# Linear attention of layer 0 in natural head rows, with one projection each for keys and queries and the gate weights loaded in the experts' stage

## The diff under test

Keys and queries of a sequence are projected once each, in the natural order of the 128 features. The one key tile serves all quartets; ScalarE writes four masked copies of the queries from one bank, by a scale and a bias that are zero outside a quartet. The values lie in rows with zeros around each head's 8 channels, so that the four quartets of a sequence add into one bank. The state adds up in a bank of its own and is copied with its off-diagonal blocks zeroed; it is multiplied at full width, once for all quartets. The normaliser comes from a running sum of the weighted keys over tokens (GpSimd's product, VectorE's scan), a product with the queries on GpSimd and a TensorE product with a block matrix. ScalarE weighs the keys for the state. `mo_wgu`'s tile holds some of these tiles, and its load moves to the experts' stage.

Cut to its core. The lines that go are in the kernel printed above, and of most hunks only the new lines are shown:

```diff
-loaded_first = [name for name in dram if name not in EXPERTS_ONLY]
+loaded_first = [name for name in dram if name not in EXPERTS_ONLY + LOADED_WITH_EXPERTS]
...
+pool.memset(W["mo_wgu"][:, 0:len(PAIR) * NT * HG * HEAD_ROW], 0.0)
+for rows in spare:
+    pool.memset(rows[:], 0.0)
...
+before_experts = W["mo_wgu"]
...
+of_seq = NT * HG * HEAD_ROW
+l0_vz = [before(of_seq * q, of_seq).rearrange("p (t r) -> p t r", t=NT) for q in PAIR]
+l0_vn = [before(of_seq * q, of_seq).rearrange("p (t j r) -> p t j r", t=NT, j=HG)[:, :, :, 0:P].rearrange(
+    "p t j (g c) -> p t g j c", c=LAT)[:, :, :, :, 0:DH] for q in PAIR]
+l0_k = [before(2 * of_seq + T * q, T) for q in PAIR]
+l0_cum = [before(2 * of_seq + 2 * T + 2 * T * q, 2 * T).rearrange("p (s t) -> p s t", s=2) for q in PAIR]
 l0_q4 = [cut(q, 2048, HG, T) for q in PAIR]
 l0_kcs = [cut(q, 4096, NT, 2, P) for q in PAIR]
+l0_inv = [cut(q, 4096, T) for q in PAIR]
...
+l0_st = [cut(q, 6144, NT - 1, 2 * P).rearrange("p c (s d) -> p c s d", s=2) for q in PAIR]
...
 for g in range(GROUPS):
     sp.dma_start(ex_wd[g], dram["mo_wd2"][:, g]).then_inc(sg["e_wd"], 16)
+    sp.dma_start(W["mo_wgu"][:, NE1 * P * g:NE1 * P * (g + 1)],
+                 dram["mo_wgu"][:, NE1 * P * g:NE1 * P * (g + 1)]).then_inc(sg["e_wgu"], 16)
...
+    pool.tensor_tensor(l0_cum[q], l0_k[q].unsqueeze(1).broadcast_to([P, 2, T]),
+                       W["l0_cs_feat"], ALU.mult).then_inc(sg["l0_kc"], 1)
+    pool.wait_ge(sg["l0_q"], q + 1)
+    pool.tensor_tensor(l0_qcs[q], l0_q[q].unsqueeze(1).broadcast_to([P, 2, T]),
+                       W["l0_cs_feat"], ALU.mult).then_inc(sg["l0_qcs"], 1)
 for m in range(2 * QUARTETS):
+    if m in (4, 8):
+        q = m // 4 - 1
+        pool.wait_ge(sg["l0_summed"], 2 * (q + 1))
+        pool.wait_ge(sg["l0_qcs"], q + 1)
+        pool.tensor_tensor(l0_cum[q], l0_cum[q], l0_qcs[q],
+                           ALU.mult).then_inc(sg["l0_weights"], 1)
     pool.wait_ge(sg["l0_probt"], m + 1)
     send_rows(pool, sg, (m,))
...
+def take_keys_values(q):
     for half in range(2):
         dve.wait_ge(sg["l0_kv_mm"], 2 * q + half + 1)
+        if half == 0:
+            dve.wait_ge(sg["l0_turn"], q + 1)
+        kv = bank[KV_BANK[q][half]].rearrange("p (t d) -> p t d", t=2)
         bias = W["l0_bkv"].unsqueeze(1)
         dve.tensor_tensor(B[q][:, 2 * half:2 * half + 2], kv[:, :, 0:D],
...
+def take_state(q, c):
+    dve.wait_ge(sg[f"l0_state_mm{q}"], c + 1)
+    dve.tensor_tensor(l0_st[q][:, c], bank[6 + q][:, 0:2 * P].rearrange("p (s c) -> p s c", s=2),
+                      W["l0_diag"].unsqueeze(1).broadcast_to([P, 2, P]),
+                      ALU.mult).then_inc(sg[f"l0_state_taken{q}"], 1)
+def sum_keys(q):
+    dve.wait_ge(sg["l0_kc"], q + 1)
+    for s in range(2):
+        dve.tensor_tensor_scan(l0_cum[q][:, s], l0_cum[q][:, s], W["l0_none"], 0.0, ALU.add,
+                               ALU.add).then_inc(sg["l0_summed"], 1)
+def divide(q):
+    dve.wait_ge(sg["l0_inverse"], q + 1)
+    dve.wait_ge(sg["l0_av"], HG * (q + 1))
+    dve.tensor_tensor(l0_y[q], bank[OUT_BANK[q]], l0_inv[q], ALU.mult).then_inc(sg["l0_ctx"], 1)
+for q in PAIR:
+    take_keys_values(q)
+for c in range(QUARTETS):
+    weigh_lags(2 * c)
+    weigh_lags(2 * c + 1)
+    if c in SUM_AT:
+        sum_keys(SUM_AT.index(c))
+    if c in STATE_AT:
+        take_state(*STATE_AT[c])
+    if c == HG + 1:
+        divide(0)
+for q in PAIR:
+    i = dve.tensor_tensor(HR[q][:], A[q][:], W["l0_bo"].unsqueeze(1).broadcast_to([P, NT, D]),
+                          ALU.add)
+done(i)
+divide(1)
...
+def take_key_rows(q):
+    act.wait_ge(sg["l0_k_mm"], q + 1)
+    act.activation(l0_k[q], bank[5], ACT.Relu, bias=W["l0_rows"][:, 0:1]).then_inc(sg["l0_k"], 1)
+def take_query_rows(q):
     act.wait_ge(sg["l0_q_mm"], q + 1)
+    for j in range(HG):
+        act.activation(l0_q4[q][:, j], bank[4], ACT.Relu, bias=W["l0_rows"][:, 2 + j:3 + j],
+                       scale=W["l0_rows"][:, 2 + HG + j:3 + HG + j]).then_inc(sg["l0_q4"], 1)
+    act.activation(l0_q[q], bank[4], ACT.Relu, bias=W["l0_rows"][:, 1:2]).then_inc(sg["l0_q"], 1)
+def weigh_keys(q):
+    act.wait_ge(sg["l0_kv"], 2 * (q + 1))
+    for t in range(NT):
+        for s in range(2):
+            i = act.activation(l0_kcs[q][:, t, s], B[q][:, t], ACT.Relu,
+                               scale=W["l0_cs_tok"][:, s, t:t + 1])
+    i.then_inc(sg["l0_kcs"], 1)
+def invert(q):
+    act.wait_ge(sg["l0_norm_mm"], q + 1)
+    act.activation(l0_inv[q], bank[6 + q], ACT.Ln, bias=W["l0_eps"][:, 0:1]
                    ).then_inc(sg["l0_log"], 1)
+    act.wait_ge(sg["l0_log"], q + 1)
+    act.activation(l0_inv[q], l0_inv[q], ACT.Exp, scale=-1.0).then_inc(sg["l0_inverse"], 1)
+take_key_rows(0)
+take_query_rows(0)
+take_key_rows(1)
+weigh_keys(0)
+take_query_rows(1)
+weigh_keys(1)
+for q in PAIR:
+    invert(q)
...
+def key_rows(q):
     pe.wait_ge(sg["l0_f"], q + 1)
+    if q:
+        pe.wait_ge(sg["l0_k"], q)
+    pe.matmul(bank[5], W["l0_wqkv"][:, D:2 * D], F[q][:, PAD:], start=True,
+              stop=True).then_inc(sg["l0_k_mm"], 1)
+def query_rows(q):
+    if q:
+        pe.wait_ge(sg["l0_q"], q)
+    pe.matmul(bank[4], W["l0_wqkv"][:, 0:D], F[q][:, PAD:], start=True,
               stop=True).then_inc(sg["l0_q_mm"], 1)
+def keys_values(q):
+    pe.wait_ge(sg["l0_f"], q + 1)
     for half in range(2):
         for u in range(2):
             t = 2 * half + u
+            i = pe.matmul(bank[KV_BANK[q][half]][:, u * 2 * D:(u + 1) * 2 * D],
                           F[q][:, PAD + t * P:PAD + (t + 1) * P], W["l0_wqkv"][:, D:3 * D],
                           start=True, stop=True)
         i.then_inc(sg["l0_kv_mm"], 1)
...
 tok = slice(P * c, P * (c + 1))
 for e in range(2):
     r = rows_of(2 * half + e)
-    i = pe.matmul(twin[n % 2][:, e, tok], l0_k4[q][r, j, tok], l0_q4[q][r, j, tok],
+    i = pe.matmul(twin[n % 2][:, e, tok], l0_k[q][r, tok], l0_q4[q][r, j, tok],
...
+def state(q, c):
+    if c == 0:
+        pe.wait_ge(sg["l0_kcs"], q + 1)
+        pe.wait_ge(sg["l0_kv"], 4)
+    else:
+        pe.wait_ge(sg[f"l0_state_taken{q}"], c)
+    for s in range(2):
+        i = pe.matmul(bank[6 + q][:, s * P:(s + 1) * P], l0_kcs[q][:, c, s], l0_vn[q][:, c],
+                      start=(c == 0 and s == 0), stop=True, skip_group_check=True)
+    i.then_inc(sg[f"l0_state_mm{q}"], 1)
 def values(c4):
     q, j = divmod(c4, HG)
     pe.wait_ge(sg["l0_probt"], 2 * c4 + 2)
+    if j == 0:
+        pe.wait_ge(sg["l0_k"], 2)
+        pe.wait_ge(sg["l0_q"], q + 1)
+    into = bank[OUT_BANK[q]]
     for c in range(NT):
         tok = slice(P * c, P * (c + 1))
         for g in range(HG):
+            at = P * j + LAT * g
+            i = pe.matmul(into[rows_of(g), tok], l0_vz[q][:, c, at:at + LAT],
+                          l0_pt[(2 * c4 + g // 2) % len(l0_pt)][:, g % 2, tok],
+                          start=(c == 0 and j == 0), stop=(j == HG - 1), skip_group_check=True)
+    if j == HG - 1:
+        pe.wait_ge(sg[f"l0_state_taken{q}"], NT - 1)
+        pe.wait_ge(sg["l0_qcs"], q + 1)
+        for c in range(1, NT):
+            tok = slice(P * c, P * (c + 1))
+            for s in range(2):
+                i = pe.matmul(into[:, tok], l0_st[q][:, c - 1, s], l0_qcs[q][:, s, tok],
+                              start=False, stop=True, skip_group_check=True)
     i.then_inc(sg["l0_av"], 1)
...
+def norms(q):
+    pe.wait_ge(sg["l0_weights"], q + 1)
+    pe.wait_ge(sg[f"l0_state_taken{q}"], NT - 1)
+    for s in range(2):
+        i = pe.matmul(bank[6 + q], W["l0_diag"], l0_cum[q][:, s], start=(s == 0), stop=(s == 1))
+    i.then_inc(sg["l0_norm_mm"], 1)
+key_rows(0)
+query_rows(0)
+keys_values(0)
+keys_values(1)
+key_rows(1)
+for c4 in range(QUARTETS + 1):
     if c4 < QUARTETS:
         scores(2 * c4)
         if c4 == 0:
+            query_rows(1)
         scores(2 * c4 + 1)
+    if c4 in STATE_AT:
+        state(*STATE_AT[c4])
+    if c4 >= 1:
         values(c4 - 1)
+    if c4 in (HG, QUARTETS - 1):
+        norms(c4 // (QUARTETS - 1))
+for q in PAIR:
+    pe.wait_ge(sg["l0_ctx"], q + 1)
     for t in range(NT):
+        i = pe.matmul(pb3(q, 1)[:, t], l0_y[q][:, t * P:(t + 1) * P], W["l0_wo"], start=True,
+                      stop=True)
...
-STATE_BANK = ((4, 5, 4), (6, 7, 5))
-ROWS_BANK = ((1, 5), (6, 7))
+KV_BANK = ((2, 3), (6, 7))
+OUT_BANK = (5, 4)
+SUM_AT = (0, 3)
+STATE_AT = {0: (0, 0), 1: (0, 1), 2: (0, 2), 4: (1, 0), 5: (1, 1), 6: (1, 2)}
```

More of the change, by code:

```diff
@@ L77, in program @@
         F = pair_sb("f", [P, PAD + T])
-        VA = pair_sb("va", [P, NT * H * (DH + 1) + 24])
+        spare = [sb(f"spare{i}", [P, HG, D]) for i in range(3)]
         MV = pair_sb("mv", [P, NT, 2])
@@ L189, in _, with before @@
                                   ).then_inc(setup["fronts_clear"], 16)
-        l0_k4 = [cut(q, 0, HG, T) for q in PAIR]
+        before_experts = W["mo_wgu"]
+        def before(at, n):
+            return before_experts[:, at:at + n]
+        of_seq = NT * HG * HEAD_ROW
```

(108 more changed lines are left out.)

74 lines of the change are left out of this document (12 added, 62 removed).

## What the kernel has to compute

```python
q_prime, k_prime = jax.nn.relu(q), jax.nn.relu(k)
q_cos, q_sin = q_prime * cos_w, q_prime * sin_w      # weights by position
k_cos, k_sin = k_prime * cos_w, k_prime * sin_w
kv_cos_cumsum = jnp.cumsum(jnp.einsum('bhld,bhle->bhlde', k_cos, v), axis=2)
context_cos = jnp.einsum('bhld,bhlde->bhle', q_cos, kv_cos_cumsum)
...                                                  # and the same with sin
context = context_cos + context_sin
norm = (jnp.einsum('bhld,bhld->bhl', q_cos, jnp.cumsum(k_cos, axis=2))
        + jnp.einsum('bhld,bhld->bhl', q_sin, jnp.cumsum(k_sin, axis=2)))
output = context / (norm[..., None] + EPS)
return output.transpose(0, 2, 1, 3).reshape(b, l, e) @ out_w + out_b
```

## The kernel as it stood

| what | value |
|---|---|
| three runs, us | 5996.2, 6033.78, 6043.12; median 6033.78 |
| profiled execution | span 6032.4 us; its own time is not listed apart |
| TensorE matmuls busy | 4713.6 us, 78% |
| VectorE, ScalarE, GpSimd busy | 3697.0, 1851.2, 2161.3 us |
| DMA | 146.71 MB, 24 GB/s in the mean |

### Its profile

How to read it: one execution, slowest core, us unless ns; L and a number is a source line. 1 busy time by engine, 2 the same in 40 slices (tenths; PEclk the granted TensorE clock), 3 DMA queues, 4 the chain that set the end, 5 groups by cost and what they waited for, 6 DMA issues and landing times. The chain is left out here.

```text
span 6032.4 us, 97232 instructions
## 1 busy us (share of the span) xinstructions
PE 4713.6 (78%) x37160; PEld 2735.5 (45%) x37160; DVE 3697.0 (61%) x11081; ACT 1851.2 (31%) x2829; POOL 2161.3 (36%) x2704
## 2 busy tenths in 40 slices
PE   5979797979797979595877868778687786877772
PEld 3444445444444444363443544535435444354442
DVE  3646464646464646364768567686686766857765
ACT  2333343334333334242323224132331322412320
POOL 1323232323232222444525236153361443614525
PEclk9989898989898989797888888888888888888886
DMA  4000000000000000372000000000000000000000
GB/s 146 6 18 6 18 6 18 6 18 6 18 6 18 6 18 6 112 232 74 4 15 13 8 20 4 15 14 6 18 6 12 18 5 17 8 9 20 3 15 5
DMA packets 141914, 146.71 MB, mean 24 GB/s; under 512 B 31256, under 2 KB 126042, under 8 KB 141042
## 3 DMA queue, kind: packets, MB, share of 16 engines
q1 hardware_dynamic: 114274, 93.48, 5.3%
q0 software_dynamic: 18432, 37.79, 2.2%
q10 hardware_dynamic: 8736, 8.91, 0.5%
HBM read 69.64 MB, written 62.59 MB: 22 GB/s over the span
## 5 line engine op out<-in xcount | busy, mean ns | idle before, releaser
L792 DVE CUSTOM_DVE_ANT_0 twin<-twin,w_mask_row 128x512 f32<-128x512 f32 (+3 forms) x2048 | 951.0, 521 | 329.7 <-PE twin L1761 328.3
L1761 PE MATMUL twin<-arena 32*128 32x128 f32 (+3 forms) x4096 | 799.4, 517 | 39.6 <-DMA arena<-hres 16.8
L1779 PE MATMUL twin<-arena 32*128 32x128 f32 (+3 forms) x4096 | 784.2, 499 | 35.3 <-DVE arena L792 33.9
L1707 PE MATMUL twin<-w_ident_b 128*128 128x512 bf16 x1536 | 454.9, 450 | 383.7 <-DVE mv L752 157.9
L1435 ACT ACTIVATE arena<-twin 128x768 f32<-128x768 f32 (+1 forms) x544 | 479.3, 881 | 691.6 <-PE twin L1790 387.5
L1779 PEld LDWEIGHTS twin<-arena 32*128 32x128 f32 x4096 | 342.8, 195 | 471.7 <-issue 283.3
L695 POOL TENSOR_SCALAR ve<-mv 128x4 f32<-128x4 f32 x128 | 27.7, 216 | 1467.8 <-DVE mv L752 1467.2
L321 POOL DMA_INDIRECT got<-sorted_y,back x288 | 281.1, 976 | 539.6 <-ACT ring L1641 289.0
L1707 PEld LDWEIGHTS twin<-w_ident_b 128*128 128x128 bf16 x1536 | 157.7, 112 | 651.5 <-DVE mv L752 180.6
L313 POOL DMA_INDIRECT sorted_x<-got,w_mo_first_slots x288 | 282.4, 981 | 467.5 <-DVE ring L866 302.2
L1761 PEld LDWEIGHTS twin<-arena 32*128 32x128 f32 x4096 | 353.6, 204 | 196.8 <-issue 109.2
(11 more groups left out here) (440 smaller groups left out, 10008.1 us busy)
## 6 DMA issues: line engine op xcount, KB each, us to landing
sorted_y<-arena SPq DMA_DIRECT2D x96, 256.0 KB, 2.8
sorted_x<-zeros ACTq DMA_DIRECT2D x2, 4096.0 KB, 19.9
a<-sorted_x SPq DMA_DIRECT2D x64, 128.0 KB
b<-sorted_x SPq DMA_DIRECT2D x64, 128.0 KB, 2.5
hres<-sorted_x SPq DMA_DIRECT2D x64, 128.0 KB
sorted_x<-got,w_mo_first_slots POOLq DMA_INDIRECT x288
got<-sorted_y,back POOLq DMA_INDIRECT x288
x_out<-w_l_w SPq DMA_DIRECT2D x18, 256.0 KB, 2.3
```

Of the source, the lines that this page charges most:

```text
L792: last = dve.tensor_tensor_reduce(s[:, e, at:at + w], s[:, e, at:at + w], W["mask_row"][:, T - w:T], -1.0, 3e38, ALU.add, ALU.min, into)
L1707: pe.matmul(into, ident_b, ident_b.unsqueeze(1).broadcast_to([P, NT, P]), start=True, stop=True, skip_group_check=True)
L1761: last = pe.matmul(s[:, e, at:at + w], queries[r, P * i:P * (i + 1)], keys[r, 0:w], start=(at == 0), stop=True, skip_group_check=True)
L1779: last = pe.matmul(s[:, e, at:at + w], keys[r, P * m:P * (m + 1)], queries[r, P * m:T], start=(at == 0), stop=(tag == "l2"), skip_group_ch ...
```

## On the chip

Faster: a run takes 3.7% less time than it did.

| | before | after |
|---|---|---|
| median, us | 6022.84 (4 runs, 5996.2 to 6043.12) | 5803.62 (4 runs, 5785.49 to 5809.88) |
| ratio | | 0.9625, 95% interval 0.9594 to 0.9656 |
| profiled execution, own time; span | not listed; 6032.4 | 5804.77; 5803.2 |

A forecast was written before the change was run, and what follows sets the result against it. The prediction took TensorE to bound layer 0's attention stage: 32 us saved per pair, times 8 pairs 256 us, with the moved gate weights net nothing, gave 5,780 us, range 5,710 to 5,870.

The forecast's parts named there:

- TensorE bounds the stage of the kernel before: Layer 0's attention stage, 396.1 to 453.6 us in a pair: TensorE is the bound and VectorE waits for it between masked products.
- TensorE's cut is the whole gain: Layer 0's attention: fewer TensorE records, with an earlier first masked product, make each pair 32 us shorter.
- the 256 forecast: Layer 0's attention: 32 us saved per pair, times 8 pairs, 256 us in all.
- The narrow state records go, for 14 us a pair: TensorE in layer 0's attention: 384 narrow state records become 24 wide ones, saving about 14 us net.
- Projections, 15 us a pair: TensorE in layer 0's attention: 14 of 18 projections of 512 columns are dropped, about 15 us.
- Eight quartets in 28 to 32 us, the first at 22 us, the last divide at 55 after the input load: Layer 0's attention: quartets take 28 to 32 us; first masked product near 389, last divide near 422 after 4 us of tail.
- five evictions on ScalarE instead of eight: Start of the attention stage: fewer ScalarE evictions stand before the first masked product, which comes 7 us earlier.
- GpSimd just inside: GpSimd in the attention stage: six products, 16.5 us, and 16 sends of about 1 us, some 35 us, fit the stage.
- the rival: Attention and experts' stages: TensorE loses full clock, GpSimd slows VectorE, gate weights cost 18 us: 6,050 us; within 1% 0.04.
- The gate weights, net nothing: Load of 4.2 MB moved from the start, saving about 6 us, to the experts' stage, costing about 8.

## Review

### Why the prediction held in its total and where its steps failed

**The main cause.** The measured 219 us (6022.8 to 5803.6 us; ratio 0.9625, interval 0.9594 to 0.9656) come from layer 0's attention, which ends about 30 us earlier in each of eight pairs of sequences. The first part is TensorE's, about half of the gain by the medians and more by the profiles. With TensorE's work alone cut to that of the changed kernel (and the evictions and inverses that belong to it), the kernel before took 5902.3 us, about 100 us less, with an interval from 77 to 123. In the profiles, which show the attention apart, that cut made a pair 18.7 us shorter of the 30.1 of the whole change, and 21.1 of 31.2 in the second pair, where TensorE kept its full clock over the stage. (The profiled execution before took 15 to 25 us more than the medians of that kernel beside the experiments, so the profiles' share may be a little high.) The rest, a third by that pair and half by the medians, comes with what VectorE gave up (the weighing of keys and queries, the sums of the state and six of eight divides), and with it quartets no longer wait for an inverse each. It shows only after TensorE's cut. Without Ln, Exp and divides, 5.5 us of VectorE's time a pair among them, the kernel before took 6016.6 us against 6017.4, nothing. The weighing alone, put back on VectorE in the changed kernel, cost 23 us by the medians and 38 by the ratios. How the remainder is shared between the state's sums, the divides and the waits for the inverse was not tried.

**TensorE bounds the stage of the kernel before.** Right. In the second pair's 71 us it waited 2.9 us in all. With the divides left out, all of VectorE's 36.4 us of waiting in the same stretch were for TensorE, and the last quartets followed each other every 5.0 us.

**TensorE's cut is the whole gain.** This is the step that failed. The forecast put the gain down to TensorE's records and had nothing for what VectorE gives up. The run with TensorE's cut alone gave about 100 us (150 in the front pairs of its profile) and not the 256 forecast. VectorE's weighing set the first masked product, at 25.1 us after the input load and not at 21.8. TensorE then waited 2.9 us for the first state copy, and 7.8 us in the 51 of the stage; in the changed kernel it waited 1.5 in 41. VectorE waited 11.4 us of the 51 for inverses.

**The narrow state records go, for 14 us a pair.** Mis-sized by two. They were priced by busy time, which counts neighbours that run beside each other. By their starts 16 take 0.43 us, 0.027 each; 384 are 10.3 us, and the 24 wide ones that replace them, 12 in 1.45 us, are 2.9. The net is 7.4. Put back in the changed kernel, they cost 45 us (57 by the ratios); taken out of the kernel before, they gave 44 to 54. The Trainium skill states such an overlap in "TensorE: Matmul & The Clock Gate", under "Part 3: Packing small matmuls": products that use different groups of 32 output columns of the array can run concurrently. The trace agrees, with 0.027 us against 0.12 for a wide record.

**Projections, 15 us a pair.** A little high. Of 18 products of 512 columns 4 are left; by starts the 18 took 17.0 us and the four take 3.7, so 13.3 go. With 12 taken from the kernel before, but ScalarE's 16 evictions kept, it gained about 51 us, 6 a pair (9.7 in the profiles): TensorE now waited 4.3 us for ScalarE's eighth eviction ahead of the first scores, and 32 score records then took 2.80 us at a lower clock, where 1.72 is usual. So the changed kernel's own saving needed the evictions to go too.

**Eight quartets in 28 to 32 us, the first at 22 us, the last divide at 55 after the input load.** Near, and partly by luck. The first product came at 21.8 us, the quartets took 30.9 us (347.68 to 378.60 us), the last divide ended at 57.1. The reason given for the earlier start, five evictions on ScalarE instead of eight, was not what set it: the four query evictions had ended at 345.91 us, and the first scores started at 346.47, right behind TensorE's own key and value products, without a wait. It was TensorE that had seven products of 512 columns fewer ahead of its scores. The sum left out the scans, which the diff has: 5.4 us a pair on VectorE, put between masked products. What they cost was not tried.

**GpSimd just inside.** Right: the six products took 2.36 to 2.70 us each, 14.5 in all, and its last send of rows ended at 381.3 us, 1.8 us ahead of the last divide. That they slow VectorE beside them, a part of the rival, didn't show in the masked products, 1.22 us before and after, each with one input in PSUM. It did show in the scans, a little: 2.48 and 2.95 us a pair of scans where GpSimd's products reached into them, and 2.33 both times with the weighing back on VectorE, where none did.

**The gate weights, net nothing.** The start gave 8.5 us where 6 were said. In the experts' stage 8 us were charged and none was paid: GpSimd's first copy of expert weights came 42.97 us after the stage began before, and 42.87 us after, each time released by the sends of rows. This is the same line of GpSimd's timeline, before and then after:

```profile
2521.60 0.29 POOL L385 COPY arena<-w_mo_wgu 128x128 f32 x1 [2.02 <-DMA sorted_x<-got,w_mo_first_slots]
```

```profile
2271.85 0.29 POOL L395 COPY arena<-w_mo_wgu 128x128 f32 x1 [2.02 <-DMA sorted_x<-got,w_mo_first_slots]
```

From the beginning of the experts' stage to the load of the first later pair it was 318.6 us before and 314.6 after. In the six other profiled kernels it was 314.2 to 314.3 with the gate weights loaded there, and 313.6 to 315.2 without.

**Behind the experts.** From the load of the first later pair to the end it is 3235.2 us before and 3259.6 after, with the same instructions, so 24 us of the front's gain are missing in the profiles. Six other profiled runs had 3242 to 3263 us in that stretch, with either kernel's code. The cause of this spread was not tried, and stays open.

**The rival, that a less dense TensorE loses its full clock.** It came in part. Over this stage of the kernel before, the granted clock was 1.00 (2.4 GHz) in all eight pairs. In the changed kernel it was 1.00 in three, 0.96 in three and 0.92 in two, a mean of stretches at 2.4 and at 1.2 GHz. In the fifth pair TensorE waited 1.40 us for VectorE's first state copy, and soon behind it 32 score records took 3.11 us, where 1.72 to 2.12 is usual; from 1170 to 1180 us the clock was 0.66:

```profile
1169.98 0.71 PE L1967 MATMUL twin<-w_mo_wgu,arena 128*128 128x128 f32 x4 [1.40 <-DVE arena L889]
...
1171.97 3.11 PE L1955 MATMUL twin<-arena,w_mo_wgu 32*128 32x128 f32 x32
```

This is the same stretch of 43 us in the second and the fifth pair, with the granted clock as the third number from the end:

```profile
342.93:385.93 43.00, 41.45 (x610) 32.51 (x609) 34.41 (x47) 14.79 (x32) 31.38 (x24) 1.00 0.08 26
1158.88:1201.88 43.00, 41.60 (x593) 33.11 (x592) 30.59 (x42) 14.90 (x32) 30.51 (x22) 0.92 0.08 26
```

The fifth pair took 271.5 us and the second 268.3, with the same clock of 0.93 in what follows. So 3 us a pair go with 0.92, and over the eight pairs it is an estimated 11 us, for which the forecast time had no term. With TensorE's work alone cut, the clock of the stage fell further, to 0.87 in two pairs, which took 6.4 us more than the two at 1.00. That the wait brings the lower clock is an inference: the second pair had a wait of 1.5 us too and kept its full clock.

So the total, 5,780 forecast and 5803.6 measured, is near for reasons that partly cancel, and that is luck in part: TensorE's share was put too high, VectorE's relief was left out, and the scans, the lower clock and the later stretch weren't in the sum.

### What to carry to other kernels

Before counting the bounding engine's saved time as the gain, take the next engine's work for the same stage and see where the first would wait for it. Here TensorE, made lighter alone, waited 7.8 us in a stage of 51, and at times ran at a lower clock behind such waits; taking the divides off VectorE was worth nothing before that. Read the granted clock of the stage itself and not that of the whole run. Price matmuls that write groups of 32 rows by the distance of their starts, not by their busy time. A transfer of 4.2 MB was free beside 43 us of indirect sends, and taking it from the start, where all engines wait for the loads, gave 8.5 us.

### What the runs showed of the hardware

- Narrow matmul records (128 rows by 32 columns of weights, 128 moving columns, f32) followed each other every 0.027 us, four times as fast as wide ones at 0.12.
- A scan of 512 f32 elements a partition took 1.17 us on VectorE with no product on GpSimd beside it, where a plain product of 512 took 0.69. The Trainium skill has this in "DVE: opcode table, instruction layouts, handler registers and perf-mode slots", section 6: the built-in scan runs at half throughput. The trace agrees, with 1.7 times the plain product's time.
- Eight products of 128 columns from SBUF to SBUF took VectorE 1.66 us in the kernel before. In the run with the weighing back on VectorE they took 1.97 and, from 352.75 us on, while this product ran on GpSimd, 2.85 us:

```profile
351.78 2.36 POOL L717 TENSOR_TENSOR w_mo_wgu<-w_mo_wgu,w_l_cs_feat 128x1024 f32<-128x1024 f32 x1 [1.98 <-ACT w_mo_wgu L1517]
```

- The front pairs of the changed kernel took from 268 us, with the granted clock at 0.93, to 275 us, at 0.90. Those of the kernel before took 299 us or 305 to 306 us, at 0.94 and at 0.91 to 0.92:

```profile
367.00:666.00 299.00, 255.66 (x2596) 145.35 (x2596) 167.11 (x568) 106.94 (x152) 80.06 (x146) 0.94 0.04 12
...
1873.00:2179.00 306.00, 262.25 (x2596) 148.50 (x2596) 167.20 (x568) 107.21 (x152) 80.05 (x146) 0.91 0.04 12
```

These are stretches of one pair each in the kernel before; the columns are stretch, length, busy time of TensorE, its weight loads, VectorE, ScalarE and GpSimd, then the granted clock, the DMA share and GB/s. Steps of 6 us a pair are a fifth of what the change gained there, so one pair alone is not enough to compare.
